# A fused decoder layer: all matmuls on the full 128x128 array, small terms in fp32r

## The diff under test

The 64-row and 64-column operands of the retrieval (`qT`, `kT`, `v_sb`) get 128 rows or columns, the rest of them zeros filled once at the start. `ow_lo` has its 64 rows twice, so that the whole of `ret` (high part above, low part below) is multiplied with it; the product of the two low parts is thereby added. `expand`, `maskT` and the causal pair become fp32r; `expand` and `maskT` have 128 rows, the bias is split in two parts in place of three, and the rows behind them are zeros. The mask's transposes are fp32 over 128 columns. The second causal product moves ahead of the products that it is added to.

```diff
-        ident_bf = sb("ident_bf", [P, P], BF16)
-        causal_bf = sb("causal_bf", [P, P], BF16)
+        ident_r = sb("ident_r", [P, P], F32R)
+        causal_r = sb("causal_r", [P, P], F32R)
-        o_wT, ow_lo = sb("o_wT", [CH, E]), sb("ow_lo", [CH, E], F32R)
+        o_wT, ow_lo = sb("o_wT", [CH, E]), sb("ow_lo", [2 * CH, E], F32R)
-        NX = NBLK + 3
-        expand = sb("expand", [NX, FC, P], BF16)
+        NX = NBLK + 2
+        expand = sb("expand", [P, FC, P], F32R)
-        b1_parts = sb("b1_parts", [1, 3, FF], BF16)
+        b1_parts = sb("b1_parts", [FC, 2, P], F32R)
-        qT, kT = sb("qT", [CH, S]), sb("kT", [CH, S])
-        v_sb = sb("v_sb", [P, TC, CH])
+        qT, kT = sb("qT", [P, S]), sb("kT", [P, S])
+        v_sb = sb("v_sb", [P, TC, P])
-        nmask = sb("nmask", [P, TC, NBLK], BF16)
-        maskT = [sb(f"maskT{i}", [NX, S], BF16) for i in range(2)]
+        nmask = sb("nmask", [P, TC, P])
+        maskT = [sb(f"maskT{i}", [P, S], F32R) for i in range(2)]
...
 def ret_(b, par):                                   # tensor
-                pe.matmul(pA[0:CH, 0:S], v_sb[:, 1, :], dsc[:, 0:256], start=True, stop=False)
-                pe.matmul(pA[0:CH, 0:P], v_sb[:, 0, :], dsc[:, 256:384], start=False, stop=True)\
+                pe.matmul(pA[:, 0:S], v_sb[:, 1, :], dsc[:, 0:256], start=True, stop=False)
+                pe.matmul(pA[:, 0:P], v_sb[:, 0, :], dsc[:, 256:384], start=False, stop=True)\
 def out1(b, par):
-                    mm = product(pA[:, cols(c, E)], [(ret[:, cols(c)], ow_hi[:, :]), (ret[0:CH, cols(c)], ow_lo[:, :])])
+                    mm = product(pA[:, cols(c, E)], [(ret[:, cols(c)], ow_hi[:, :]), (ret[:, cols(c)], ow_lo[:, :])])
 def s_(b, par):
-                pe.matmul(pB[:, P:256], ident_bf[:, :], causal_bf[:, :], start=False, stop=True)
+                pe.matmul(pB[:, P:256], ident_r[:, :], causal_r[:, :], start=False, stop=True)
+                pe.matmul(pB[:, 256:384], ident_r[:, :], causal_r[:, :], start=True, stop=False)
                 for k in range(KC):
-                    pe.matmul(pB[:, 256:384], G[:, k, :], x1T[:, k, :], start=(k == 0), stop=False)
-                pe.matmul(pB[:, 256:384], ident_bf[:, :], causal_bf[:, :], start=False, stop=True)\
+                    mm = pe.matmul(pB[:, 256:384], G[:, k, :], x1T[:, k, :], start=False, stop=(k == KC - 1))
 def mt(b, par):
-                    mm = pe.transpose(pE[0:NBLK, cols(c, 64)].bitcast(BF16), nmask[:, c, :], ident_bf[:, :])
+                    mm = pe.transpose(pE[:, cols(c)], nmask[:, c, :], ident[:, :])
...
 def qkv(b, par):                                    # scalar
-                act.activation(qT[:, :], pA[0:CH, 0:S], ACT.Copy)
-                act.activation(kT[:, :], pA[CH:2 * CH, 0:S], ACT.Copy)
-                act.activation(flat(v_sb), pA[:, S:S + TC * CH], ACT.Copy).then_inc(s["v"], 1)
+                act.activation(qT[0:CH, :], pA[0:CH, 0:S], ACT.Copy)
+                act.activation(kT[0:CH, :], pA[CH:2 * CH, 0:S], ACT.Copy)
+                act.activation(v_sb[:, :, 0:CH], pA[:, S:S + TC * CH].rearrange("p (t c) -> p t c", t=TC), ACT.Copy)\
+                    .then_inc(s["v"], 1)
 def mt(b, par):
-                copy(maskT[par][0:NBLK, :], pE[0:NBLK, 0:P].bitcast(BF16), s["mt_mm"], b + 1, s["maskT"])
+                copy(maskT[par][:, :], pE[:, 0:S], s["mt_mm"], b + 1, s["maskT"])
...
             dve.wait_ge(loaded["b1"], 16)           # vector, once at the start
-            dve.tensor_copy(b1_parts[:, 0, :], b1_rest[:, 0, :]).then_inc(parts, 1)
+            dve.tensor_copy(b1_parts[:, 0, :], b1_rest).then_inc(parts, 1)
             dve.wait_ge(parts, 1)
-            dve.tensor_tensor(b1_rest[:, 1, :], b1_rest[:, 0, :], b1_parts[:, 0, :], ALU.subtract)\
-                .then_inc(made["b1_row"], 1)
-            dve.wait_ge(made["b1_row"], 1)
-            dve.tensor_copy(b1_parts[:, 1, :], b1_rest[:, 1, :]).then_inc(parts, 1)
-            dve.wait_ge(parts, 2)
-            dve.tensor_tensor(b1_parts[:, 2, :], b1_rest[:, 1, :], b1_parts[:, 1, :], ALU.subtract)\
+            dve.tensor_tensor(b1_parts[:, 1, :], b1_rest, b1_parts[:, 0, :].bitcast(F32), ALU.subtract)\
                 .then_inc(parts, 1)
```

More of the change, by code:

```diff
@@ L10 @@
 F32R = mybir.dt.float32r
-BF16 = mybir.dt.bfloat16
 P = 128
@@ L128, in decoder_kernel @@
         be_wide = work[:, 2, 256:512].rearrange("p (k n) -> p k n", k=KC)
-        b1_parts = sb("b1_parts", [1, 3, FF], BF16)
+        b1_parts = sb("b1_parts", [FC, 2, P], F32R)
         late = sb("late", [P, 4, 512])
-        b1_rest = late[0:1, :, :].rearrange("o n e -> o (n e)").rearrange("o (n f) -> o n f", n=2)
+        b1_rest = late[0:FC, 0, 0:P]
         powers = sb("powers", [P, 3])
@@ L223, in decoder_kernel @@
             ("qkv_w", "o_hi", "o_full", "M_hi", "M_full", "Mc", "Wcv_hi", "v_hi", "W1_hi", "w1_hi", "w2_hi"))}
-        REST = {n: i + 1 for i, n in enumerate(("o_lo", "M_lo", "Wcv_lo", "v_lo", "W1_lo", "w1_lo", "w2_lo"))}
+        REST = {n: i + 1 for i, n in enumerate(("o_lo", "o_lo2", "M_lo", "Wcv_lo", "v_lo", "W1_lo", "w1_lo", "w2_lo"))}
         s_x = [sem(f"s_x{i}") for i in range(2)]
@@ L310, in first_loads @@
                 sp.dma_start(mirror, hankel).then_inc(made["pow_dma"], 16)
-                fetch(b1_rest[:, 0, :], fb1.rearrange("(o n) -> o n", o=1), "b1")
+                fetch(b1_rest, fb1.rearrange("(c m) -> c m", m=P), "b1")
                 fetch(raw["a"][:, :, :], rows(WqT), "M")
@@ L329, in first_loads @@
                 fetch(raw_w2, rows(w2T), "w2")
[L331 to L335, removed]
+                sp.wait_ge(made["bias_parts"], 2)
+                sp.wait_ge(made["expand"], 4)
+                for n in range(2):
+                    sp.dma_start(expand[NBLK + n:NBLK + n + 1, :, :].bitcast(F32),
+                                 b1_parts[:, n, :].bitcast(F32)).then_inc(made["bias_rows"], 16)
             def load(b, par):
@@ L393, in _ @@
             pool.memset(eps_xattn[:, :], EPS_XATTN).then_inc(made["fills"], 1)
-            pool.memset(causal_bf[:, :], 0.0).then_inc(made["ident"], 1)
+            pool.memset(qT[:, :], 0.0).then_inc(made["fills"], 1)
+            pool.memset(kT[:, :], 0.0).then_inc(made["fills"], 1)
+            pool.memset(v_sb[:, :, :], 0.0).then_inc(made["fills"], 1)
+            pool.memset(causal_r[:, :].bitcast(F32), 0.0).then_inc(made["ident"], 1)
             pool.wait_ge(made["ident"], 3)
-            pool.affine_select(out=causal_bf[:, :], in_=causal_bf[:, :], compare_op=ALU.is_ge, fill=-BIG, base=0,
-                               pattern=[[-1, P]], channel_multiplier=1).then_inc(made["ident"], 1)
@@ L399, in _ @@
-            pool.tensor_copy(ident_bf[:, :], ident[:, :]).then_inc(made["ident"], 1)
+            pool.affine_select(out=causal_r[:, :], in_=causal_r[:, :].bitcast(F32), compare_op=ALU.is_ge, fill=-BIG,
+                               base=0, pattern=[[-1, P]], channel_multiplier=1).then_inc(made["ident"], 1)
+            pool.tensor_copy(ident_r[:, :], ident[:, :]).then_inc(made["ident"], 1)
             ex = expand[0:NBLK, :, :]
-            pool.memset(expand[:, :, :], 1.0).then_inc(made["expand"], 1)
+            pool.memset(expand[:, :, :].bitcast(F32), 0.0).then_inc(made["expand"], 1)
@@ L403, in _ @@
             pool.wait_ge(made["expand"], 1)
-            pool.affine_select(out=ex, in_=ex, compare_op=ALU.is_ge, fill=0.0, base=0,
+            pool.memset(ex.bitcast(F32), 1.0).then_inc(made["expand"], 1)
+            pool.wait_ge(made["expand"], 2)
+            pool.affine_select(out=ex, in_=ex.bitcast(F32), compare_op=ALU.is_ge, fill=0.0, base=0,
                                pattern=[[P, FC], [1, P]], channel_multiplier=-BLK).then_inc(made["expand"], 1)
-            pool.wait_ge(made["expand"], 2)
@@ L407, in _ @@
-            pool.affine_select(out=ex, in_=ex, compare_op=ALU.is_ge, fill=0.0, base=BLK - 1,
+            pool.wait_ge(made["expand"], 3)
+            pool.affine_select(out=ex, in_=ex.bitcast(F32), compare_op=ALU.is_ge, fill=0.0, base=BLK - 1,
                                pattern=[[-P, FC], [-1, P]], channel_multiplier=BLK).then_inc(made["expand"], 1)
-            for par in range(2):
-                pool.memset(maskT[par][:, :], 1.0).then_inc(made["fills"], 1)
+            pool.memset(nmask[:, :, :], 0.0).then_inc(made["fills"], 1)
@@ L411, in _ @@
             pool.memset(prob[:, :, :], -1.0).then_inc(made["fills"], 1)
             pool.memset(top4[:, :, :], -1.0).then_inc(made["fills"], 1)
-            pool.wait_ge(made["fills"], 3)
+            pool.wait_ge(made["fills"], 7)
+            pool.memset(nmask[:, :, NBLK:NX], 1.0).then_inc(made["fills"], 1)
             own = made["fills"]
@@ L541, in ret_ @@
                 after(pe, s["dsc"], b + 1)
-                pe.matmul(pA[0:CH, 0:S], v_sb[:, 1, :], dsc[:, 0:256], start=True, stop=False)
-                pe.matmul(pA[0:CH, 0:P], v_sb[:, 0, :], dsc[:, 256:384], start=False, stop=True)\
```

(45 more changed lines are left out.)

## What the kernel has to compute

```python
x = _layernorm(x + retrieval(x))        # 64 channels: q, k, v = x @ w; scores * decay, causal; @ v; @ o_w.T * out_scale
x = _layernorm(x + xattn(x, ctx_1024))  # causal attention, cross attention, 256x256 relu layer, 3 inner layer norms
x = _layernorm(x + ffn(x))              # router: top 4 of 16 blocks of 64 hidden units
# of the ffn, per token:
h = einsum('nd,ibd->nib', xf, w1b) + b1b           # 16 blocks x 64 = 1024 hidden
h = relu(where(mask[:, :, None], h, 0))
y = einsum('nib,dib->nd', h, w2b) + b2
```

## Where the time went without the edit

| | |
|---|---|
| median of 3 runs | 1105.58 us (1104.16 to 1105.75) |
| span of the profiled execution | 1104.0 us |
| busy: PE, DVE, ACT, POOL | 1064.9, 878.8, 403.3, 518.1 us |
| matmul instructions | 7840 |
| granted TensorE clock, mean | 0.992 |
| chain that ended last | PE 90%, DVE 6% |
| longest waits in total | POOL for DVE 435.9 us; ACT for PE 201.7 and 152.0 us |

### Its profile

One profiled execution on the slowest core, in us unless ns is written; L12 is line 12 of the kernel. 1 busy time (PEld: TensorE's weight loads), 2 busy tenths in 40 slices (PEclk: granted clock), 3 DMA queues, 4 the chain that ended last, 5 costly groups with the idle time before them and its releaser, 6 DMA issues.

```text
span 1104.0 us, 22249 instructions
## 1 busy us (share of the span) xinstructions
PE 1064.9 (96%) x7840; PEld 939.6 (85%) x7840; DVE 878.8 (80%) x2389; ACT 403.3 (37%) x1102; POOL 518.1 (47%) x698
## 2 busy tenths in 40 slices
PE   5788999999999999999999999999999999999997
PEld 4577888889888889988888888888988888988886
DVE  3578788888888888888888888888888888888873
ACT  2443333433333433333343333343333344333321
POOL 3056435544544544544554454454454454445540
PEclk8899999999999999999999999999999999999999
DMA  7400011011111001111001111100111100100000
GB/s 155 145 25 25 25 34 34 1 34 35 34 33 33 8 25 33 33 33 33 31 2 33 33 33 33 33 0 33 33 33 33 33 19 14 33 10 10 11 18 22
DMA packets 42100, 35.23 MB, mean 32 GB/s; under 512 B 13009, under 2 KB 41809, under 8 KB 42066
## 3 DMA queue, kind: packets, MB, share of 16 engines
q1 hardware_dynamic: 42066, 34.79, 10.7%
HBM read 26.39 MB, written 8.39 MB: 31 GB/s over the span
## 4 chain that ended last, share of the span: by engine, by line
PE 90%; DVE 6%; SPq 2%; DMA 1%; issue 1%; ACT 0%; POOL 0%; POOLq 0%; DVEq 0%
PE pH L718 19%; PE pH L736 15%; PE pA L490 10%; PE pV L490 9%; PE pB L490 7%; PE pC L490 5%; PE pH L721 5%; PE pD L490 4%; PE pE L490 2%; PE pB L609 2%; PE pE L573 2%; PE pA L542 2%; PE pB L612 1%; PE pB L573 1%; PE pB L619 1%; PE pC L573 1%
## 5 line engine op out<-in xcount | busy, mean ns | idle before, releaser
L419 POOL TENSOR_TENSOR ve<-mv,eps_xattn 128x2 f32<-128x2 f32 x96 | 19.3, 201 | 319.0 <-DVE mv L975 319.0
L718 PE MATMUL pH<-x2T_hi,w_hi 128*128 128x256 f32 x512 | 163.1, 319 | 1.1 <-DVE work L1151 1.1
L421 POOL TENSOR_TENSOR rstd<-ve,half 128x2 f32<-128x2 f32 x192 | 144.6, 753 | 15.0
L971 DVE BATCH_NORM_STATS2 st<-work 128x6 f32<-128x256 f32 x384 | 144.6, 418 | 6.6
L736 PE MATMUL pH<-w_hi,hid_hi 128*128 128x256 f32 x512 | 145.8, 285 | 0.0
L736 PE MATMUL pH<-w_lo,hid_hi 128*128 128x256 f32 x512 | 142.9, 279 | 0.0
L736 PE MATMUL pH<-w_hi,hid_lo 128*128 128x256 f32 x512 | 142.7, 279 | 0.0
L718 PE MATMUL pH<-x2T_lo,w_hi 128*128 128x256 f32 x512 | 142.5, 278 | 0.0
L718 PE MATMUL pH<-x2T_hi,w_lo 128*128 128x256 f32 x512 | 142.4, 278 | 0.0
L889 ACT ACTIVATE hid_hi<-pH 128x512 fp32r<-128x512 f32 x128 | 76.4, 597 | 152.0 <-PE pH L721 152.0
L982 DVE TENSOR_SCALAR work<-work,mv,rstd 128x256 f32<-128x256 f32 x256 | 120.0, 510 | 3.0 <-POOL rstd L421 1.8
(11 more groups left out here) (209 smaller groups left out, 3001.5 us busy)
## 6 DMA issues: line engine op xcount, KB each, us to landing
x_sb<-in_x SPq DMA_DIRECT2D x32, 256.0 KB, 2.8
xT_sb<-in_xT SPq DMA_DIRECT2D x32, 256.0 KB, 3.1
out<-work SPq DMA_DIRECT2D x32, 256.0 KB, 2.2
ctx_sb<-in_ctxT SPq DMA_DIRECT2D x32, 120.0 KB, 3.0
work<-in_w1T SPq DMA_DIRECT2D x1, 1024.0 KB, 11.3
work<-in_w2T SPq DMA_DIRECT2D x1, 1024.0 KB, 13.7
work<-in_basisT SPq DMA_DIRECT2D x1, 256.0 KB, 3.2
work<-in_WqT SPq DMA_DIRECT2D x1, 256.0 KB, 4.9
```

Of the source, the lines that this page charges most:

```text
L419: pool.tensor_tensor(ve[k][:, :], mv[k][:, :, 1], eps[:, :], ALU.add).then_inc(s_ve[k], 1)
L421: pool.tensor_tensor(rstd[k][:, :], ve[k][:, :], half[:, :], ALU.pow).then_inc(s_rstd[k], 1)
L718: pe.matmul(pH[f % 2][:, cols(n, S)], lhs, rhs, start=(m == 0), stop=False)
L971: t = dve.bn_stats(st[k][:, c, :], src[:, c, :])
```

## Expected

TensorE was taken as the bound, busy all of a batch's 32.68 us. Saving 3.8 us a batch, 32 times, allowed about 982 us; with 19 us given back and 3 for causal products, 1002 us was predicted, 978 to 1040.

## Measured

The edit saved 9.8% of the run time.

| | before | after |
|---|---|---|
| median | 1104.87 us (1103.71 to 1105.75, 4 runs) | 997.8 us (995.96 to 999.11, 4 runs) |
| ratio | | 0.9023, 95% interval 0.8996 to 0.9049 |
| span of the profiled execution | 1104.0 us | 997.4 us |
| busy: PE, DVE | 1064.9, 878.8 us | 950.3, 874.8 us |
| matmul instructions | 7840 | 7840 |

The same number of matmuls takes 107 us less; the granted clock is the same. A batch is the distance between two starts of the same product in neighbouring batches.

A forecast was written before the change was run, and what follows sets the result against it.

The forecast's parts named there:

- The mask's term: Around the 19-row mask product: 0.30 us lost to array size, eight times a batch, 2.4 us to gain.
- The output projection's term: Output projection changing between 128 and 64 rows: four products in 1.25 us instead of 0.47, 0.78 us lost.
- Retrieval: Retrieval on 64 rows or columns: an estimated 0.35 us a batch lost to array size.
- Scores and the mask's transposes: Scores, and the mask's transposes on 16 columns: estimated losses of 0.2 and 0.1 us a batch.
- VectorE gives back 0.6 us a batch, 19 us: Steady state: some steps will now wait for VectorE, so 0.6 us a batch of the gain, 19 us, doesn't arrive.
- fp32r causal products cost up to 10 us: 64 causal products in fp32r may cost up to 0.15 us each, under 10 us; 3 counted.
- the rival: Order, not size, causes losses; all stay; multi-pass fp32r causal products add 10 us: 1115 us; slower by over 0.2%: 0.03.
- 1 to 2 us gained at the start: At the kernel's start, the shorter bias split saves 1 to 2 us.
- the factor of 32: Whole kernel: the gain of 3.8 us a batch counted 32 times, 123 us.

## Afterwards

### Why the prediction was right, and where its terms were off

The forecast was 1002 us (978 to 1040); the time is 997.8 us.

The main cause: TensorE was the limit, and whenever two neighbouring products used the array in different sizes (19, 64 or 128 rows; 16, 64 or 128 columns), the second one's weight load didn't run ahead during the first product, and TensorE stood for it. With the mask product alone on all 128 rows, still in bf16, the kernel before fell from 1106.7 to 1045.3 us; with the mask product alone put back on 18 rows, in fp32r, the kernel after rose from 997.8 to 1091.8 us. With the low part of the output projection alone back on 64 rows it took 1019.1 us, with the retrieval's value operand alone back on 64 columns 1007.3 us. The scores and the mask's transposes were not changed by themselves; their share is read from starts.

Point by point:

- The mask's term was put at 2.4 us a batch (eight times 0.30). It measured 2.11 us: the kernel before with the full-size bf16 mask took 30.57 us a batch. The 0.30 us were read at a mask product with a hidden-layer product on either side. Two of the eight have transposes behind them, whose weight load is shorter, 0.14 us. By the mean starts those two cost 0.23 to 0.24 us each and the other six 0.25 to 0.28. The kernel before, then the kernel after, then the transposes' load in the kernel before (shortest, median, longest in ns):

```profile
532.56 0.44 PE L649 MATMUL pC<-ident,prc 128*120 128x128 f32 x2
532.75 0.36 PE L609 MATMUL pB<-x1T_hi,G_hi 128*128 128x256 f32 x1
...
541.09 0.38 PE L654 MATMUL pC<-ident,prc 128*120 128x128 f32 x2
541.22 0.36 PE L614 MATMUL pB<-x1T_hi,G_hi 128*128 128x256 f32 x1
...
L649 PEld LDWEIGHTS pC<-ident,prc x64: 133/140/143, 62.0 to 1046.8; 128*120 128x120 f32 x64
```

  These transposes lost 0.06 us behind a small product; a product with a 0.19 us load lost about 0.10 (505.65 to 505.88, 0.23 us in place of 0.12).
- The output projection's term was put at 0.78 us and measured 0.73 (29.77 against 29.05 us a batch). Retrieval, put at 0.35 us, measured 0.34 (29.39 against 29.05).
- Scores and the mask's transposes were put at 0.2 and 0.1 us: too small. From the last product ahead of the transposes to the first one behind the scores it took 2.35 us before and 1.80 us after, 0.55 us less in place of 0.3:

```profile
528.01 0.28 PE L490 MATMUL pB<-x1T_hi,M_lo 128*128 128x256 f32 x1
530.36 0.39 PE L718 MATMUL pH<-x2T_hi,w_hi 128*128 128x256 f32 x1
...
537.56 0.28 PE L495 MATMUL pB<-x1T_hi,M_lo 128*128 128x256 f32 x1
539.36 0.36 PE L724 MATMUL pH<-x2T_hi,w_hi 128*128 128x256 f32 x1
```

- "VectorE gives back 0.6 us a batch, 19 us": this step failed. It counted VectorE's waits for ScalarE's copies as work that stays. They were the room it had: between 100 us and the end of the steady state its waits for `prcT_hi` fell from 36.4 to 9.4 us in total, those for `x1T_hi` from 24.4 to 8.4, those for the output projection from 41.8 to 4.3. TensorE waited for VectorE 1.8 us in all, as before (1.7 us).
- "fp32r causal products cost up to 10 us", of which 3 were counted: they cost nothing, nor did they run in several passes, as the rival had it. One starts 0.06 us ahead of its follower, as in bf16. The pair is 0.08 us a batch longer and the four fp32 instructions behind it 0.09 shorter.
- "1 to 2 us gained at the start": the first retrieval starts 1.0 us earlier (17.66 against 18.66 us). What failed is the factor of 32. The full gain of 3.63 us a batch is there only from the fifth retrieval to the last, 27 batches, 98.1 us. While the pipeline fills, from the first retrieval to the fifth, 1.5 us are gained, and behind the last one 6.0. Together this is the 106.6 us by which the spans differ, where 32 times 3.63 would be 116. In the filling, TensorE also waits for weights from memory: it idled 8.4 us for `be_wide`, which VectorE builds once `rw_sb` has landed, against 2.05 us before, and had that product only at 32.15 us, against 30.11.

So the total was near by luck in part: errors on both sides cancelled. Too little gain was forecast by the give-back of 19 us that did not come, by 3 us for causal products that cost nothing, and by about 8 us in scores and transposes. Too much was forecast by 9 us in the mask term, by some 10 us for the first and last batches, by 2 us in the output projection, and by 5 us (0.15 us a batch) that the unchanged second ffn product became slower, for a reason that stays open.

### What to carry to other kernels

Look down the form column of TensorE's timeline for neighbours with different rows x columns. Where TensorE is the limit, a small product among full-size ones cost here about its own weight load and that of the product behind it, 0.23 to 0.38 us. Pad the small operand with zeros to the size of its neighbours (rows cost nothing: an 18-row load took 0.18 us and a 128-row load 0.19), or, if it can't be padded, put the small products side by side; that took back half of it here. Operands of 120 rows or 120 columns beside 128 needed no padding: those products kept starting 0.12 us apart.

The waits of the second engine, read from a profile in which the first one was the limit, were room here and not work. Subtract its busy time from the new length of a batch, before giving anything back.

### What the runs showed of the hardware that was not expected

- Rows don't lengthen a weight load: 0.09 us for 19 rows and 0.10 us for 128 rows in bf16, 0.18 us for 18 rows and 0.19 us for 128 rows in fp32r. The Trainium skill, TensorE: Matmul & The Clock Gate, section LDWEIGHTS (loading the stationary operand), says that it is the columns that matter, and the rows agree. Fewer columns shorten the load as shown, but by less than in proportion: in fp32, 0.13 us for 64 columns against 0.19 for 128; in bf16, 0.087 us for 16 columns against 0.091 for 128. The loads of fp32 transposes took 0.14 us with 128 columns.
- After a bf16 product on the full array the next fp32r product is shown 0.04 us later (505.24 to 505.28), and the one after that 0.20 us later; the three together take no longer than three fp32r ones.
- The second ffn product's 48 instructions took 5.83 us a batch in the kernel after and in its three variants (mask on 18 rows, output projection on 64 rows, retrieval on 64 columns), and 5.68 to 5.69 us in the kernel before and its two variants. That is 0.15 us a batch, about 5 us in all. It doesn't follow the speed of the batch: the variant with the mask on 18 rows takes 32.07 us a batch and has the slow form. Nothing in those products was changed. The cause stays open; the place of the operands in SBUF, which the wider tiles shift, is one candidate, and was not tried.
